# Decoder layer on eight cores: cross-attention scores on two 64-row halves, joined self-attention scores, first weights in halves

### What is the reference?

```python
x = layernorm(x + attn(x))           # q, k RMS-normed per head; y = softmax(q k^T / 4) v
                                     # y -= (y . v/|v|) v/|v|, per head; then y @ w_proj.T
x = layernorm(x + xattn(x, ctx))     # biased q, k, v; softmax only within blocks of 8 tokens
x = layernorm(x + ffn(x))            # (silu(x Wg^T) * (x Wu^T)) Wd^T, 768 hidden units,
                                     # integer weights, scaled by 1/127
```

### What was edited?

The first weights are loaded as two halves of the contraction dimension (all of q, k and v), one on ScalarE's queue and one on SyncE's, and tile 0 is multiplied by half. The buffer of spread keys holds four heads per row instead of eight; the cross scores use rows 0 to 63 and rows 64 to 127 apart, into two banks. The two steps of self-attention scores of a tile become one. The copy of the odd heads' queries moves from VectorE to ScalarE. The banks and the order of steps on every engine are changed with it; the cast of the down weights on GpSimd moves behind three steps of the feed-forward part. The bias loads stand behind those of the context both before and after; only their definition moves in the file. The constants of the block mask are built for 64 rows, twice; this, the renamed banks in the steps that use them and most of the reordering are left out here.

```diff
-X_BANK = (4, 5, 0, 1)
-GATE_BANK = (2, 4)
-UP_BANK = (3, 5)
-DOWN_BANK = (6, 7, 6, 7)
+X_BANK = (4, 5, 6, 7)
+SCORE_BANK = (2, 0, 2, 0)
+P_BANK = (4, 5, 4, 5)
+X2_BANK = (6, 7, 4, 5)
+GATE_BANK = (2, 0)
+UP_BANK = (3, 1)
+DOWN_BANK = X2_BANK
...
-        k_spread = place("k_spread", [P, C, H // C, NT * P], F32)
+        k_spread = place("k_spread", [P, C, HG, NT * P], F32)
...
-        hid_hi = beside("hid_hi", [P, 2 * UNITS, 2, 2, P], F32R, "k_spread")
-        hid_lo = beside("hid_lo", [P, 2 * UNITS, 2, 2, P], F32R, "k_spread", WORD[F32] * 2 * UNITS * 4 * P)
+        hid_hi = place("hid_hi", [P, 2 * UNITS, 2, 2, P], F32R)
+        hid_lo = beside("hid_lo", [P, 2 * UNITS, 2, 2, P], F32R, "k_spread")
...
-            def load_values_weights():
-                sp.dma_start(wqkv[:, :, 2 * D:3 * D], w_qkv[:, :, 2 * D:3 * D]).then_inc(sem("wv"), 16)
+            def load_qkv_weights(c):
+                sp.dma_start(wqkv[:, c, :], w_qkv[:, c, :]).then_inc(sem(f"wqkv{c}"), 16)
...
+                sp.wait_ge(sem("k_zero"), 2)
+                for h in range(P // DH):
                     rows = slice(DH * h, DH * (h + 1))
-                    sp.dma_start(k_spread[rows, :, h, :], k_feat[rows, :, :, :].rearrange("p c t k -> p c (t k)"))\
...
+                    sp.dma_start(k_spread[rows, :, h % HG, :], k_feat[rows, :, :, :].rearrange("p c t k -> p c (t k)"))\
                         .then_inc(sem("k_spread"), 16)
...
             load_x(0)
+            load_qkv_weights(1)
             load_x(1)
-            load_values_weights()
             load_x(2)
...
-            def load_queries_keys_weights():
-                for c in range(C):
-                    act.dma_start(wqkv[:, c, 0:2 * D], w_qkv[:, c, 0:2 * D]).then_inc(sem(f"wqk{c}"), 16)
+            def load_qkv_weights(c):
+                act.dma_start(wqkv[:, c, :], w_qkv[:, c, :]).then_inc(sem(f"wqkv{c}"), 16)
...
+            def copy_odd(t):
+                act.wait_ge(sem("qk_turned"), t + 1)
+                if t >= 2:
+                    act.wait_ge(sem("scores_done"), t - 1)
+                act.activation(q_m[:, t % 2, :, 1, :], ps[:, QK_BANK[t], 0:D].rearrange("p (c t) -> p c t", c=C), ACT.Copy,
+                               scale=parity[:, 1:2]).then_inc(sem("q_odd"), 1)
...
             def exps(t, c):
-                act.wait_ge(sem("scores_done"), C * t + c + 1)
+                act.wait_ge(sem("scores_done"), t + 1)
...
-            load_queries_keys_weights()
+            load_qkv_weights(0)
             logs_and_exps()
+            square_values(0)
             square(0)
             copy_values(0)
-            square_values(0)
+            copy_values(1)
             log_mean(0)
...
-            weights_float(pool, 2)
...
             hidden_low(pool, 0, 2)
+            weights_float(pool, 2)
             hidden_low(pool, 1, 0)
...
-            def clear_keys():
-                dve.memset(k_spread[:, :, :, :].rearrange("p c h t -> p (c h t)"), 0.0).then_inc(sem("k_zero"), 1)
+            def clear_keys(n):
+                dve.memset(k_spread[:, n, :, :].rearrange("p h t -> p (h t)"), 0.0).then_inc(sem("k_zero"), 1)
...
             residual3(0)
             statistics3(0)
+            spread3(0)
             residual3(1)
-            spread3(0)
             statistics3(1)
             spread3(1)
             norm3(0)
             residual3(2)
+            statistics3(2)
+            spread3(2)
             residual3(3)
-            statistics3(2)
             statistics3(3)
-            spread3(2)
             spread3(3)
...
+            def qkv_half(t, c):
+                first, last = c == 0, c == C - 1
+                pe.wait_ge(sem(f"wqkv{c}"), 16)
+                i = pe.matmul(ps[:, QK_BANK[t], :], x_in[:, t, c, :], wqkv[:, c, 0:2 * D], start=first, stop=last)
+                if last:
+                    i.then_inc(sem("qk_done"), 1)
+                i = pe.matmul(ps[:, V_BANK[t], 0:D], x_in[:, t, c, :], wqkv[:, c, 2 * D:3 * D], start=first, stop=last)
+                if last:
+                    i.then_inc(sem("v_done"), 1)
+
+            def qkv_first(t):
+                pe.wait_ge(sem(f"x_in{t}"), 16)
+                qkv_half(t, 0)
+
+            def qkv_second(t):
+                qkv_half(t, 1)
...
-            def scores(t, c):
-                if t == 0 and c == 0:
+            def scores(t):
+                if t == 0:
                     pe.wait_ge(sem("v_out"), NT)
                     pe.wait_ge(sem("v_squares"), NT)
                 else:
-                    pe.wait_ge(sem("exp_done"), C * t + c)
-                if c == 0:
-                    pe.wait_ge(sem("k_out"), t + 1)
-                    pe.wait_ge(sem("q_even"), t + 1)
-                    pe.wait_ge(sem("q_odd"), t + 1)
-                for r in range(ROWS):
-                    rows = slice(32 * r, 32 * (r + 1))
-                    i = pe.matmul(ps[:, r, c * D:(c + 1) * D], k_t[rows, t % 2, c, :], q_m[rows, t % 2, c, :, :].rearrange("p a t -> p (a t)"),
-                                  start=True, stop=True)
+                    pe.wait_ge(sem("exp_done"), C * t)
+                pe.wait_ge(sem("k_out"), t + 1)
+                pe.wait_ge(sem("q_even"), t + 1)
+                pe.wait_ge(sem("q_odd"), t + 1)
+                for c in range(C):
+                    for r in range(ROWS):
+                        rows = slice(32 * r, 32 * (r + 1))
+                        i = pe.matmul(ps[:, r, c * D:(c + 1) * D], k_t[rows, t % 2, c, :],
+                                      q_m[rows, t % 2, c, :, :].rearrange("p a t -> p (a t)"), start=True, stop=True)
                 i.then_inc(sem("scores_done"), 1)
...
                     pe.wait_ge(sem("k_spread"), NKEYS)
                     pe.wait_ge(sem("mask"), 2)
+                    pe.wait_ge(sem("exp_done"), C * NT)
+                if t >= 2:
+                    pe.wait_ge(sem("s_sub"), t - 1)
                 pe.wait_ge(sem("q_feat"), C * (t + 1))
-                for g in range(G):
-                    pe.matmul(ps[STRIP * g:STRIP * (g + 1), X_BANK[t], :], mask_q[:, :], mask_k[:, :, :].rearrange("p h k -> p (h k)"),
+                halves = [(r, slice(HALF * r, HALF * (r + 1)), g, slice(STRIP * g, STRIP * (g + 1))) for r in range(2) for g in range(G)]
+                for r, rows, g, strip in halves:
+                    pe.matmul(ps[strip, SCORE_BANK[t] + r, 0:D], mask_q[rows, :], mask_k[rows, :, :].rearrange("p h k -> p (h k)"),
                               start=True, stop=False)
                 for c in range(C):
-                    for g in range(G):
-                        strip = slice(STRIP * g, STRIP * (g + 1))
-                        i = pe.matmul(ps[strip, X_BANK[t], c * D:(c + 1) * D], q_feat[:, t % 2, c, strip],
-                                      k_spread[:, c, :, t * P + STRIP * g:t * P + STRIP * (g + 1)], start=False, stop=c == C - 1)
+                    for r, rows, g, strip in halves:
+                        i = pe.matmul(ps[strip, SCORE_BANK[t] + r, c * P:(c + 1) * P], q_feat[rows, t % 2, c, strip],
+                                      k_spread[rows, c, :, t * P + STRIP * g:t * P + STRIP * (g + 1)], start=False, stop=c == C - 1)
                 i.then_inc(sem("xs_done"), 1)
...
-            qk(0)
-            v(0)
-            qk(1)
+                pe.matmul(ps[:, WARM_BANK, 0:WARM_COLS], warm[:, :], warm[:, :].unsqueeze(1).to_broadcast([P, WARM_COLS // P, P]),
+                          start=True, stop=True)
+            qkv_first(0)
+            qkv_second(0)
             v(1)
             v(2)
+            qk(1)
+            v(3)
             turn_qk(0)
             keys(0)
             keys(1)
             turn_qk(1)
-            v(3)
+            qk(2)
             values(0)
-            scores(0, 0)
-            qk(2)
-            scores(0, 1)
+            scores(0)
             qk(3)
-            scores(1, 0)
+            turn_qk(2)
             weighted_values(0, 0)
             weighted_values(0, 1)
+            scores(1)
+            turn_y(0)
             values(1)
-            scores(1, 1)
-            turn_y(0)
-            turn_qk(2)
+            scores(2)
...
             gate_up(1, 1)
-            down(1, 0)
             gate_up(1, 2)
             down(0, 0)
             down(0, 1)
             down(0, 2)
+            down(1, 0)
             down(1, 1)
             down(1, 2)
             down(2, 0)
             down(2, 1)
+            down(2, 2)
             down(3, 0)
             down(3, 1)
-            down(2, 2)
             down(3, 2)
 
...
```

More of the change, by code:

```diff
@@ L19 @@
 HG = 4
+HALF = P // 2
 ROWS = P // 32
@@ L424, in _ @@
             exp_root(1)
+            copy_odd(0)
+            key_feat(0)
+            copy_values(2)
             copy_keys(0)
-            square_values(2)
-            key_feat(0)
-            copy_keys(1)
+            copy_odd(1)
             copy_even(1)
@@ L431, in _ @@
             copy_values(3)
-            exps(0, 0)
```

(137 more changed lines are left out.)

122 lines of the change are left out of this document (42 added, 80 removed).

### Where does the old version spend its time?

The page is one execution under the profiler, slowest core; times in us unless marked ns, Lnnn a source line. Parts: engine busy times, 40 slices in busy tenths (PEclk is TensorE's granted clock), DMA queues, the critical chain, the costliest instruction groups (busy, mean ns, idle before and its releaser), DMA issues.

```text
span 86.4 us, 1941 instructions; the slowest of 8 cores (86.2 to 86.4 us)
## 1 busy us (share of the span) xinstructions
PE 74.5 (86%) x728; PEld 52.3 (60%) x728; DVE 57.6 (67%) x142; ACT 40.9 (47%) x83; POOL 36.4 (42%) x58
## 2 busy tenths in 40 slices
PE   2997979999999997999988999994889999999300
PEld 1333545485338664557947857652589999999200
DVE  2599989975156596553888696979666633368860
ACT  2302386362589388576425617265632954750000
POOL 5998013020964223530552223231462196569040
PEclk9999999999999999999999999999999999999985
DMA  1889989999993012313100000000000000000122
GB/s 13 254 185 320 290 98 242 260 287 313 320 284 115 0 40 44 72 21 62 33 8 0 0 0 0 11 0 0 0 8 0 0 0 0 0 0 0 61 92 90
DMA packets 7112, 7.62 MB, mean 88 GB/s; under 512 B 3392, under 2 KB 5824, under 8 KB 7104
## 3 DMA queue, kind: packets, MB, share of 16 engines
q1 hardware_dynamic: 6816, 6.98, 30.3%
q10 hardware_dynamic: 288, 0.52, 1.9%
HBM read 5.90 MB, written 0.52 MB: 74 GB/s over the span
## 4 chain that ended last, share of the span: by engine, by line
PE 69%; DVE 14%; ACT 6%; issue 5%; POOL 1%; POOLq 1%; ACTq 0%; DVEq 0%
PE ps L1051 13%; DVE k_spread L577 8%; PE ps L1067 7%; PE ps L917 6%; PE ps L993 5%; PE ps L886 4%; PE ps L935 4%; PE ps L971 4%; PE ps L1008 4%; PE ps L964 4%; PE ps L956 4%; PE ps L902 2%; ACT e L342 2%; PE ps L1025 2%; PE ps L1015 2%
## 5 line engine op out<-in xcount | busy, mean ns | idle before, releaser
L496 POOL TENSOR_TENSOR rstd<-ve,minus_half 128x1 f32<-128x1 f32 x12 | 6.6, 550 | 12.1 <-DVE ve L663 12.1
L342 ACT ACTIVATE e<-ps 128x1024 f32<-128x1024 f32 x8 | 8.2, 1025 | 5.2 <-PE ps L917 5.0
L202 POOL TENSOR_TENSOR hid_lo<-hid,hid_hi 128x512 fp32r<-128x512 f32 x6 | 7.7, 1296 | 5.2 <-ACT hid_hi L408 5.2
L886 PE MATMUL ps<-wqkv,x_in 128*128 128x512 f32 x16 | 8.1, 620 | 0.1
L577 DVE MEMSET k_spread<- 128x8192 f32 x1 | 6.9, 6885 | 1.6 <-issue 1.6
L741 DVE SCALAR_TENSOR_TENSOR hid<-ps,silu 128x512 f32<-128x512 f32 x6 | 4.1, 690 | 5.7 <-ACT silu L403 4.6
L667 DVE TENSOR_SCALAR x_tok<-x_tok,mv,rstd 128x256 f32<-128x256 f32 x12 | 5.3, 439 | 2.3 <-POOL rstd L496 2.0
L1051 PE MATMUL ps<-x_hi,wgate 128*128 128x256 f32 x24 | 6.1, 289 | 0.5 <-issue 0.5
L657 DVE BATCH_NORM_STATS2 st<-x_tok 128x6 f32<-128x256 f32 x12 | 5.0, 424 | 2.2 <-POOL x_tok L196 2.1
L182 POOL TENSOR_TENSOR y_along<-v_one,y_dot 128x256 f32<-128x256 f32 x4 | 2.5, 620 | 9.2 <-DVE y_dot L647 9.2
L917 PE MATMUL ps<-q_m,k_t 32*128 32x256 f32 x64 | 5.7, 426 | 0.7 <-ACT k_t L327 0.3
(11 more groups left out here) (108 smaller groups left out, 191.5 us busy)
## 6 DMA issues: line engine op xcount, KB each, us to landing
igate<-in_w_gate SPq DMA_DIRECT2D x1, 768.0 KB, 8.3
iup<-in_w_up SPq DMA_DIRECT2D x1, 768.0 KB, 10.2
idown<-in_w_down SPq DMA_DIRECT2D x1, 768.0 KB, 12.8
v_spread<-v_rows SPq DMA_DIRECT2D x16, 34.0 KB, 2.0
wqkv<-in_w_qkv ACTq DMA_DIRECT2D x2, 256.0 KB, 4.4
x_in<-in_x_feat SPq DMA_DIRECT2D x4, 128.0 KB, 4.9
wxkv<-in_w_kv SPq DMA_DIRECT2D x1, 512.0 KB, 6.6
ctx_in<-in_ctx_feat SPq DMA_DIRECT2D x4, 128.0 KB, 6.1
```

Of the source, the lines that this page charges most:

```text
L202: eng.tensor_tensor(hid_lo[:, k, :, :, :].rearrange("p j t k -> p (j t k)"), hid[:, k % 2, :], f32(hid_hi[:, k, :, :, :].rearrange("p j t ...
L342: act.activation(e[:, t % 2, c, :, :], ps[:, 0:ROWS, c * D:(c + 1) * D], ACT.Exp, scale=SCORE_SCALE / 4)\
L496: pool.tensor_tensor(rstd[n - 1][:, t:t + 1], ve[n - 1][:, t:t + 1], minus_half[:, :], ALU.pow).then_inc(sem(f"rstd{n}"), 1)
L886: i = pe.matmul(ps[:, QK_BANK[t], :], x_in[:, t, c, :], wqkv[:, c, 0:2 * D], start=c == 0, stop=c == C - 1)
```

### How fast was the old version?

| | |
|---|---|
| median of three runs | 89.52 us |
| the profiled execution's own time | 89.53 us |
| span of the profiled core (instructions only) | 86.4 us |
| TensorE (PE) busy | 74.5 us, 86% |
| TensorE weight load (PEld) busy | 52.3 us, 60% |
| VectorE (DVE) busy | 57.6 us, 67% |
| ScalarE (ACT) busy | 40.9 us, 47% |
| GpSimd (POOL) busy | 36.4 us, 42% |
| share of the chain that ended last | PE 69%, DVE 14%, ACT 6%, issue 5%, POOL 1% |
| exps of the self-attention scores, L342 on ACT | 8 of them, 8.2 us, 1025 ns each |
| cast of a feed-forward weight, L214 on POOL | 3 of them, 1467, 1464 and 1462 ns |
| low part of the hidden units, L202 on POOL | 6 of them, 7.7 us, 1296 ns each |
| mean granted TensorE clock, 8 cores | 0.979 to 0.999 of full speed |

### Faster or slower?

Run time went down by 3.5%.

The changed kernel took 86.32 us (median of four runs) against 89.47 us for the kernel before beside it: ratio 0.9646, 95% interval 0.9614 to 0.9678, so 3.5% faster. Beside the later experiments, on another chip, it took 85.78 us against 89.56 us: 0.9579 (0.953 to 0.9627). In some executions the cores of a die show a lower granted clock and the time is longer (one of the four here took 92.11 us), so every ratio, and every time that is compared on that other chip, is made from the mean of the executions without this.

The account below looks back on a forecast made before the run. TensorE was taken to bound the kernel (busy 86% of the span, 69% of the chain of waits). Gains of 1.1 + 1.5 + 0.8 less 0.6 made 2.8 us, forecasting 86.7 us, range 85.0 to 88.9 us.

Parts of the forecast that it names:

- Start: Start of the kernel: memset of spread keys halves, two TensorE waits are covered by v(3) and halved loads; gain 1.1 us.
- Cross scores: Cross-attention scores on TensorE: a tile falls from 1.19 to about 0.8 us; gain 1.5 us over four tiles.
- End: Tail of the kernel: tiles 2 and 3 finish apart, half the paired additions and statistics leave; gain 0.8 us.
- Joined scores and new order: Self-attention: joined scores wait for both exps of the tile before, odd copies load ScalarE, mostly covered; loss 0.6 us.
- The rival with 91.7 us: One 1.025 us exp exposed per tile, cast delays last down products 1.47 us; chance of over 1% slower 0.07.

### Why the prediction came near

The prediction said 86.7 us and the kernel takes 86.3, and this is in part luck. Two of its four terms had the wrong sign, and on the slowest core their errors cancelled: 3.2 us were lost up to the first turned queries and 3.2 us gained behind them. And 1.4 of the 3.2 us by which the time fell lie outside the spans, where the prediction had no term.

**The main cause.** The gain comes from TensorE's stretch between the first turned queries and the first cross score, which fell from 30.8 us to 26.9 to 27.6 us. Joined scores take TensorE 1.1 us less: in the kernel before with the scores joined alone, busy time in the stretch fell from 29.68 to 28.59 us. But that kernel was 2.8% slower than before (92.05 against 89.56 us), since idle time rose from 1.11 to 4.69 us. In the changed kernel the new order of steps keeps idle time at 0.81 us; with the scores split again there, the stretch went back to 30.16 us. So it is the joined step and the order that covers its exps together; in the two kernels that had one without the other, neither does it alone. A better place for the split steps was not looked for. About 0.9 us of the fall is only moved: the value product of tile 3 now runs ahead of the stretch, in time in which TensorE had waited 0.78 us for tile 0's norm. Another 0.4 us is the turning of tile 3's weighted values, which now runs behind the first cross score. That leaves 1.9 to 2.6 us. What the copies of the odd heads on ScalarE do by themselves was not tried. The Trainium skill, "TensorEngine Tiling (Array Packing)", Key Properties, says that a switch of tiling mode drains TensorE. The 64 pieces of 32-row scores took 5.7 us in eight steps and 4.6 us in four, which agrees; no run separates the drain from other costs of starting a step.

**Point by point.**

- Start, predicted 1.1 us of gain from a shorter memset, covered waits and halved loads: wrong. This was the step that failed. It read one core, where the weights had come in time, and took the halves for no slower. A 384 KB piece gates the first product where a 256 KB piece did, and on two cores the first product began at 7.3 to 7.5 us, on two more at 6.3 and 6.5 us, instead of by 5.1 us. On these four cores tile 0's q/k/v products then took 4.4 to 4.5 us instead of 3.0 to 3.7 us, on two of them partly at the 1.2 GHz level, on the other two at a recorded clock of 1.00. With the first weights loaded as before, in the changed kernel, the time was 84.68 instead of 85.78 us: the halves cost 1.1 us. Even then the first turned queries came at 13.0 to 14.3 us, against 13.2 us in the kernel before, as the q/k/v products of other tiles stand ahead of them. The shorter memset does free tile 0 (squares reduced from 8.6 us on instead of 10.1 us on the earliest core, which then turned its first queries 1.0 us earlier), but the slowest core decides.
- Cross scores, predicted 1.5 us: right. 0.78 us a tile for 0.8, and with the full width put back the cross-attention took 1.67 us longer on every core. The stretch shrank by only 1.2 us net, since the 0.4 us of turning tile 3's weighted values moved into it.
- End, predicted 0.8 us: half of it is shown. What stands behind the last matmul fell from 5.6 to 4.8 us, but with the old end put back alone only 0.4 us returned. The other 0.4 us need not be the order's: the kernel before with only its first loads changed, whose end is the old one, took 5.1 to 5.2 us there on six of eight cores, with the same 2.7 us of VectorE and 1.1 us of GpSimd work. The gate-to-down stretch gave 0.2 us back.
- Joined scores and new order, predicted as a loss of 0.6 us: wrong in sign. The stretch became 3.2 us shorter on the slowest core, 1.9 us without what only moved. The prediction saw the longer wait for exps, which is real (3.6 us of new idle time with the old order), but neither the 1.1 us of work that the joined step saves nor the new order's power to cover the wait.
- The rival with 91.7 us, exposed exps and a cast in the way: waits behind late exps appear with joined scores in the old order (2.1 us for a copy that stands between them); in the changed kernel's stretch TensorE's only wait, 0.81 us, is for VectorE. The cast of 1.47 us fits between two low parts of the hidden units. The gate-to-down stretch grew by 0.2 us, and with the cast back at its early place it stayed at 17.85 us, so the cast is not the reason.

Sum for the slowest core's span: +2.6, +0.6, -3.2, -1.2, +0.2, -0.8, that is -1.8 us. The time itself fell by 3.2 us. The 1.4 us more are no accident of one execution: outside the slowest span lay 1.7 to 1.8 us in all 34 executions of the changed kernel and its variants, and 1.8 to 3.4 us in those of the kernel before. Their cause stays open.

### What carries over to other kernels?

Read the first loads on every core, not on the one that is shown: when a late fixed step (here a 6.9 us memset) is shortened, the spread of the loads that it had hidden comes out, and the slowest core is what counts. Keep the piece that gates the first product small. Joining two steps saves their start-up, but lengthens what must be covered before the next one; change the order of the steps with it, and judge both together by the busy and the idle time of the engine in that stretch. When stretches are compared, look for steps that only moved across a cut.

### What did the runs show of the hardware?

- The same 384 KB load landed after 3.7 us on core 3 and after 6.4 us on core 1 of one execution, and which core was late differed from run to run; each of the eight cores has the same loads to make.
- On core 1 TensorE had no matmul for 2.77 us behind the warm-up. Its granted clock fell to 0.50 between 7.6 and 8.0 us, when it was already busy (from 7.32 us on), and stayed there to 11 us. On core 7, with 2.84 us, it was the same. On cores 2 and 5, with 1.57 and 1.79 us, the record stays at 1.00, and yet their products of tile 0 took as long.
- The score products of a tile on 64 rows and 32 columns of the array took 0.55 us for 32 pieces of 128 columns, against 0.86 us for 16 pieces of 256 columns on the full 128 rows: twice the pieces at half the columns, and 0.64 of the time. Counted to the end of the last piece they took 0.64 and 1.04 us, and 32 pieces of only 68 columns (weighted cross values) 0.68 us, so the number of pieces seems to limit here; no run isolates it.
